# Held-back down-projection for one query tile, a final norm by halves on three engines, deeper rings

### What is the reference?

```python
S, D, INTER = 512, 1024, 2752
x = x + layernorm(attention(layernorm(x)))          # 32 heads, ALiBi, causal
xt = layernorm(x)
g = einsum('th,ih->ti', xt, w_gate.astype(f32)) * s_gate
u = einsum('th,ih->ti', xt, w_up.astype(f32)) * s_up
h = silu(g) * u
y = einsum('ti,hi->th', h, w_down.astype(f32)) * s_down
x = x + layernorm(y)                                # (y - mean) / sqrt(var + 1e-5)
```

### What does the change do?

In the loop the down-projection of token tile 1 is done for inner tiles 0 to 15 only; its last six are done behind the loop, two of them before and four after the last matmuls of token tile 0. For the second half of the columns the order of the inner tiles is turned round. The rings of the down weights and of h go from 3 to 6 buffers, laid over the attention output and other dead buffers. In the final norm VectorE takes the statistics of a half right behind its scaling; token tile 0 is scaled by ScalarE and gets its residual from GpSimd in both halves; token tile 1 is first centred, one half on VectorE and one on ScalarE, while GpSimd makes the inverse root, and VectorE then scales it and adds the residual in one instruction for each half. The reduction of the largest weight magnitude moves ahead of the last two inner tiles and its end (w_peak) behind token tile 0's statistics, and SyncE waits for the stores after its branch instead of ahead of it.

```diff
@@ -45,8 +46,8 @@
-RAW, GU_RING, WD_RING, H_RING = 6, 4, 3, 3
-LAG = 2
+RAW, GU_RING, WD_RING, H_RING = 6, 4, 6, 6
+LAG, LATE = 2, 6
...
+        o_hi_at = cursor[0]
-        h_lo = [sb(f"h_lo{n}", [P, QW], F32R, at=stack_at + 19 * KB + KB * n) for n in range(H_RING)]
+        h_lo = [sb(f"h_lo{n}", [P, QW], F32R, at=wv_at + 24 * KB + KB * n) for n in range(H_RING)]
-        wd_at = [v_at + 8 * KB * GU_RING, v_at + 8 * KB * GU_RING + 4 * KB, wv_at + 24 * KB]
+        wd_at = [v_at + 8 * KB * GU_RING + 4 * KB * n for n in range(EARLY)] + [o_hi_at + 4 * KB * n for n in range(WD_RING - EARLY)]
-        out_shift_ready, out_scaled, out_added = sem("out_shift_ready"), sem("out_scaled"), sem("out_added")
+        out_shift_ready, out_scaled = sem("out_shift_ready"), sem("out_scaled")
+        mean_taken, out_centred = sem("mean_taken"), sem("out_centred")
...
@@ -373,16 +376,18 @@
             sp.dma_start(w_max_row[:], w_max_p[:]).then_inc(w_row_ready, 16)
             for t in range(SLOTS):
                 store_out(0, t)
-            for t in range(SLOTS):
-                sp.wait_ge(out_stored[t], 16 * OH)
             sp.wait_ge(w_peak_ready, 1)
             with sp.If(sp.value_load(w_peak[0:1, 0:1].bitcast(I32), min_val=0) > EXACT_BITS):
+                for t in range(SLOTS):
+                    sp.wait_ge(out_stored[t], 16 * OH)
                 for j in range(IT):
                     load_hidden(1, j)
                 for t in range(SLOTS):
                     store_out(1, t)
                 for t in range(SLOTS):
                     sp.wait_ge(out_stored[t], 2 * 16 * OH)
+            for t in range(SLOTS):
+                sp.wait_ge(out_stored[t], 16 * OH)
         @block.tensor
...
@@ -606,38 +611,44 @@
                                                   stop=(k == len(passes) - 1 and c == KC - 1))
                     mm.then_inc(gu_done, 1)
-            def down(run, tiles, low):
-
-                for t in range(SLOTS):
-                    for n in range(OH):
-                        for j in tiles:
-                            tile, count = run * IT + j, rows_of(j)
-                            if t == 0 and n == 0:
-                                pe.wait_ge(wd_hi_ready, tile + 1)
-                                pe.wait_ge(h_lo_ready, tile + 1)
-                                if low:
-                                    pe.wait_ge(wd_seen, tile + 1)
-                            if j == 0:
-
-                                wait(pe, res_added, OH * t + n + 1)
-                                wait(pe, ffn_out, (run - 1) * SLOTS * OH + OH * t + n + 1)
-                            hi, lo, wh = h_hi[tile % H_RING], h_lo[tile % H_RING], wd_hi[tile % WD_RING]
-                            passes = [(hi, wh), (lo, wh)] + ([(hi, wd_lo[raw_slot(j)])] if low else [])
-                            for k, (hs, ws) in enumerate(passes):
-                                mm = nc.tensor.matmul(o_bank[t][n][:], hs[0:count, t * P:(t + 1) * P],
-                                                      ws[0:count, n * N:(n + 1) * N], start=(j == 0 and k == 0),
-                                                      stop=(j == IT - 1 and k == len(passes) - 1))
-                            if t == SLOTS - 1 and n == OH - 1:
-                                mm.then_inc(down_done, 1)
-                            elif j == IT - 1:
-                                mm.then_inc(out_done, 1)
+            def down(run, t, tiles, low, last=False):
+
+                for n in range(OH):
+                    for j in (tiles[::-1] if n else tiles):
+                        tile, count = run * IT + j, rows_of(j)
+                        if n == 0:
+                            pe.wait_ge(wd_hi_ready, tile + 1)
+                            pe.wait_ge(h_lo_ready, tile + 1)
+                            if low:
+                                pe.wait_ge(wd_seen, tile + 1)
+                        if j == 0:
+
+                            wait(pe, res_added, OH * t + n + 1)
+                            wait(pe, ffn_out, (run - 1) * SLOTS * OH + OH * t + n + 1)
+                        hi, lo, wh = h_hi[tile % H_RING], h_lo[tile % H_RING], wd_hi[tile % WD_RING]
+                        passes = [(hi, wh), (lo, wh)] + ([(hi, wd_lo[raw_slot(j)])] if low else [])
+                        ends = last and j == (tiles[0] if n else tiles[-1])
+                        for k, (hs, ws) in enumerate(passes):
+                            mm = nc.tensor.matmul(o_bank[t][n][:], hs[0:count, t * P:(t + 1) * P],
+                                                  ws[0:count, n * N:(n + 1) * N], start=(j == 0 and k == 0),
+                                                  stop=(ends and k == len(passes) - 1))
+                    if last and (t, n) != (SLOTS - 1, OH - 1):
+                        mm.then_inc(out_done, 1)
+                if t == SLOTS - 1:
+                    mm.then_inc(down_done, len(tiles))
             def hidden_layer(run, low):
                 for j in range(IT):
                     gate_up(run, j, low)
                     if j >= LAG:
-                        down(run, [j - LAG], low)
-                down(run, range(IT - LAG, IT), low)
+                        down(run, 0, [j - LAG], low)
+                        if j - LAG < IT - LATE:
+                            down(run, 1, [j - LAG], low)
+
+                down(run, 0, range(IT - LAG, IT - 1), low)
+                down(run, 1, range(IT - LATE, IT - LATE + 2), low)
+                down(run, 0, [IT - 1], low, True)
+                down(run, 1, range(IT - LATE + 2, IT), low, True)
             for t in range(SLOTS):
                 transpose_y(t)
...
@@ -769,16 +780,16 @@
                 norm = OUT_NORM + SLOTS * run
                 act.wait_ge(ffn_out, SLOTS * OH * run + OH)
-                act.wait_ge(out_shift_ready, SLOTS * run + 1)
+                act.wait_ge(out_shift_ready, run + 1)
                 for n in range(OH):
                     part = res[0][:, n * N:(n + 1) * N]
                     nc.scalar.activation(part, part, ACT.Identity, bias=shift[:, 2, 0:1],
                                          scale=rstd[:, norm % STATS:norm % STATS + 1]).then_inc(out_scaled, 1)
                 act.wait_ge(ffn_out, SLOTS * OH * (run + 1))
-                act.wait_ge(out_shift_ready, SLOTS * (run + 1))
-                nc.scalar.activation(res[1][:, N:DIM], res[1][:, N:DIM], ACT.Identity, bias=shift[:, 2, 1:2],
-                                     scale=rstd[:, (norm + 1) % STATS:(norm + 1) % STATS + 1]).then_inc(out_scaled, 1)
+                act.wait_ge(mean_taken, run + 1)
+                nc.scalar.activation(res[1][:, N:DIM], res[1][:, N:DIM], ACT.Identity,
+                                     bias=shift[:, 2, 1:2]).then_inc(out_centred, 1)
             for t in range(SLOTS):
...
@@ -833,7 +844,7 @@
                 n = norms[0] % STATS
                 for k, half in enumerate(halves):
                     if ready[k]:
-                        dve.wait_ge(*ready[k])
+                        dve.wait_ge(*(ready[k]() if callable(ready[k]) else ready[k]))
                     ins = nc.vector.bn_stats(bn[:, n, k, :], half)
                 link(ins)
                 link(nc.vector.bn_aggr(mean_var[:, n, :], bn[:, n].rearrange("p a s -> p (a s)")))
...
@@ -1017,6 +1028,11 @@
             def hidden_layer(run):
                 for k in range(IT):
                     tile, rows = run * IT + k, rows_of(k)
+                    if run == 0 and k == IT - EARLY:
+
+                        dve.wait_ge(gu_seen, 2 * IT)
+                        dve.wait_ge(wd_seen, IT)
+                        nc.vector.tensor_reduce(w_max_p[:], w_max[:], AX.X, ALU.max).then_inc(w_max_ready, 1)
                     ahead = EARLY if run == 0 else GU_RING - 1
                     if k + ahead < IT:
@@ -1038,44 +1054,37 @@
             def finish(run):
+                def scaled(t, h):
+                    at, done = slice(h * N, (h + 1) * N), SLOTS * OH * run + OH * t + h + 1
+                    if (t, h) != (SLOTS - 1, OH - 1):
+                        dve.wait_ge(out_done, done - run)
+                    else:
+                        dve.wait_ge(down_done, (run + 1) * IT)
+                    nc.vector.tensor_tensor(res[t][:, at], o_bank[t][h][:], sd_row[:, at], ALU.mult).then_inc(ffn_out, 1)
+                    return ffn_out, done
                 dve.wait_ge(x1_ready, SLOTS)
                 for t in range(SLOTS):
                     wait(dve, out_stored[t], 16 * OH * run)
-                    for h in range(OH):
-                        at, done = slice(h * N, (h + 1) * N), SLOTS * OH * run + OH * t + h + 1
-                        if (t, h) != (SLOTS - 1, OH - 1):
-                            dve.wait_ge(out_done, done - run)
-                        else:
-                            dve.wait_ge(down_done, (run + 1) * IT)
```

(57 more changed lines are left out.)

### Where does the old version spend its time?

The page is one execution under the profiler, slowest core; times in us unless marked ns, Lnnn a source line. Parts: engine busy times, 40 slices in busy tenths (PEclk is TensorE's granted clock), DMA queues, the critical chain, the costliest instruction groups (busy, mean ns, idle before and its releaser), DMA issues.

```text
span 394.5 us, 6124 instructions; the slowest of 8 cores (380.1 to 394.5 us)
## 1 busy us (share of the span) xinstructions
PE 353.2 (90%) x2148; PEld 307.9 (78%) x2148; DVE 259.2 (66%) x469; ACT 207.9 (53%) x359; POOL 127.6 (32%) x111
## 2 busy tenths in 40 slices
PE   1699999699999999983999889799999999999980
PEld 1488888598888989772777668599999999999950
DVE  4695017377567577785478737999877777777354
ACT  1522026255563657564669726567676567654312
POOL 0838646456254555557275401400000000000002
PEclk9999999699999999997799969889999999999995
DMA  6940886747274455888475120999999787700002
GB/s 164 347 136 2 223 205 175 240 162 187 70 160 148 114 160 158 255 228 209 143 205 229 50 111 23 334 322 365 321 346 309 256 292 304 242 8 2 0 3 110
DMA packets 27132, 72.16 MB, mean 183 GB/s; under 512 B 5477, under 2 KB 10741, under 8 KB 24406
## 3 DMA queue, kind: packets, MB, share of 16 engines
q1 hardware_dynamic: 27098, 71.73, 58.7%
HBM read 64.38 MB, written 7.42 MB: 182 GB/s over the span
## 4 chain that ended last, share of the span: by engine, by line
PE 71%; DVE 9%; issue 7%; DMA 5%; ACT 4%; POOL 2%; SPq 1%; DVEq 0%; ACTq 0%; POOLq 0%
PE bank L605 22%; PE bank L432 12%; PE bank L627 10%; PE bank L408 9%; PE bank L552 5%; PE bank L533 4%; PE bank L478 3%; PE bank L525 3%; DMA wv_raw<-in_w_v 2%; DVE probs L950 2%; ACT pt_hi L719 2%; DVE bn L837 2%; DMA k_stack<-qk_dram 1%; DMA w_raw<-in_w_qk 1%; DVE o_t L965 1%
## 5 line engine op out<-in xcount | busy, mean ns | idle before, releaser
L972 DVE TENSOR_TENSOR pt_lo<-bank,pt_hi 128x256 fp32r<-128x256 f32 x64 | 35.6, 558 | 38.2 <-ACT pt_hi L719 36.6
L1096 POOL TENSOR_TENSOR rstd<-var_eps,neg_half 128x1 f32<-128x1 f32 x10 | 5.5, 550 | 162.1 <-DVE var_eps L840 162.0
L712 ACT ACTIVATE probs<-probs,neg_max 128x256 f32<-128x256 f32 x64 | 38.2, 613 | 28.4 <-DVE neg_max L950 26.4
L916 DVE TENSOR_REDUCE w_max<-gu_raw 128x1 f32<-128x1024 int32 (+1 forms) x44 | 51.9, 1184 | 0.0
L605 PE MATMUL bank<-yt_hi,gu_hi 128*128 128x256 f32 (+1 forms) x352 | 50.9, 289 | 0.7 <-ACT yt_hi L748 0.7
L605 PE MATMUL bank<-yt_lo,gu_hi 128*128 128x256 f32 (+1 forms) x352 | 50.1, 286 | 0.0
L605 PEld LDWEIGHTS bank<-yt_hi,gu_hi 128*128 128x128 f32 (+1 forms) x352 | 47.8, 195 | 2.6 <-ACT yt_hi L748 1.1
L605 PEld LDWEIGHTS bank<-yt_lo,gu_hi 128*128 128x128 f32 (+1 forms) x352 | 46.1, 193 | 0.0
L950 DVE CUSTOM_DVE_ANT_0 probs<-bank,mask 128x256 f32<-128x256 f32 x64 | 33.1, 552 | 19.4 <-PE bank L525 17.8
L736 ACT ACTIVATE gu_hi<-gu_raw 128x1024 fp32r<-128x1024 int32 (+1 forms) x44 | 44.9, 1029 | 0.0
L1125 POOL TENSOR_TENSOR w_lo<-w_raw,w_hi 128x1024 fp32r<-128x1024 f32 x16 | 38.5, 2404 | 1.3
(11 more groups left out here) (94 smaller groups left out, 718.6 us busy)
## 6 DMA issues: line engine op xcount, KB each, us to landing
gu_raw<-in_w_gu SPq DMA_DIRECT2D x21, 1024.0 KB, 8.4
wd_raw<-in_w_down SPq DMA_DIRECT2D x21, 512.0 KB, 9.6
w_raw<-in_w_qk SPq DMA_DIRECT2D x16, 512.0 KB, 6.0
k_stack<-qk_dram SPq DMA_DIRECT2D x24, 256.0 KB, 5.3
wv_raw<-in_w_v SPq DMA_DIRECT2D x8, 512.0 KB, 8.4
qk_dram<-qk_parts SPq DMA_DIRECT2D x16, 256.0 KB, 2.5
wo_raw<-in_w_out SPq DMA_DIRECT2D x8, 512.0 KB, 7.8
q_stack<-qk_dram SPq DMA_DIRECT2D x24, 128.0 KB
```

Of the source, the lines that this page charges most:

```text
L712: nc.scalar.activation(pr, pr, ACT.Exp, bias=neg_max[:, m % 2, i:i + 1], scale=-1.0).then_inc(exp_done, 1)
L916: nc.vector.tensor_reduce(top, src, AX.XY if w < 2 else AX.X, ALU.max, apply_absolute_value=True).then_inc(seen, 1)
L972: nc.vector.tensor_tensor(pt_lo[n % 2][at], tr_bank[i][:, 0:WIDTH[i]].rearrange("p (j q) -> p j q", q=P), pt_hi[n % 2][at].bitcast(F32), A ...
```

### What were the times without the change?

| what | value |
|---|---|
| cores, shortest and longest span | core 6: 380.1 us at granted clock 0.982; core 4: 394.5 us at 0.951 |
| busy in the span | PE 353.2 us (90%), DVE 259.2 (66%), ACT 207.9 (53%), POOL 127.6 (32%) |
| hidden layer, one inner tile in the chain of waits | PE L605 3.83 us, then PE L627 1.84 us |
| PE busy in 270 to 350 us | 80.0 of 80.0 us, granted clock 1.00 |
| two matmuls of 128 rows of L627, start to start | 0.46 us (377.36, 377.82, 378.27) |
| end of PE's last matmul | 383.51 us |
| one half of a token tile on DVE: scale by sd_row L1051, statistics L837, scale and subtract L1064 | 0.69, 0.64, 0.54 us |
| aggregate L839, epsilon L840 on DVE; inverse root L1096, shift L1103, add L1113 on POOL | 0.21, 0.15; 0.55, 0.26, 1.26 us |
| one store of half a tile | 256 KB, 2.1 us from issue to landing |
| w_peak L1078 on DVE | starts at 389.03 us, 0.27 us |

### What was predicted before the run?

It took TensorE as busy without a gap through the hidden layer and counted only from the last matmuls: 387.1 + 1.9 + 0.3 = 389.3 instead of 394.5 us; 392.55 less 5.2 gave 387.4 us, 8 in 10 between 385.6 and 389.4.

### Faster or slower?

The kernel now needs 0.98% less time.

The changed kernel took 390.46 us (median of 20 executions, 387.9 to 417.64) against 395.93 us for the kernel before, taken again 20 times beside it (391.55 to 422.65). The ratio is 0.9902, with a 95% interval of 0.9876 to 0.9929: 3.9 us less (2.8 to 4.9), faster by 1%. Forecast were 5.2 us less and 387.4 us, counted from a kernel before at 392.55 us. The medians of all twenty lie 5.5 us apart, but the ratio leaves out the executions in which a whole die ran at a lower clock, and it is the ratio that is read here.

A forecast was written before the change was run, and what follows sets the result against it.

The forecast's parts named there:

- Step one: At TensorE's end: eight switches between 64-row and 128-row matmuls before, four after; about 0.8 us less, last matmul near 382.7 us.
- Step two: In the final norm: VectorE ends about 4.4 us behind the last matmul instead of 5.6, near 387.1 us instead of 389.1.
- Step three: At the exit: TensorE's branch leaves the path; 1.9 us for the last store plus 0.3, ending at 389.3 instead of 394.5.
- The forecast's way to the other side: Whole kernel: a slowest core granted 0.02 less clock costs some 9 us, ending near 397 us; slower by over 2% 0.02.

### Why the forecast had the sign and the place right and was too large

**The outcome.** The kernel became 1% faster (ratio 0.9902, 0.9876 to 0.9929), and what the traces show of it is a shorter stretch behind TensorE's last matmul: 10.87 to 9.13 us on average over the cores of one profiled execution, 1.74 us (0.65 in the norm, 1.1 in the exit), with another 0.58 us from the down-projection, 2.3 us together. The forecast said 5.2 us less, 387.4 us; it was 3.9 us less and 390.46 us. Two things lie in the miss. The forecast counted from 392.55 us, the median of three executions, and twenty gave 395.93 us for the same kernel: 0.9902 of 392.55 is 388.7 us, inside the range of 385.6 to 389.4, and the absolute time is outside it. And the gain itself was put 1.3 us too high; in the traces its steps come to 2.3 us, not 5.2. The step that failed is the third, the exit: its term of 2.2 us from VectorE's last operation to the end measured 4.18 us, because the engines' jumps over unused code, moved into the stretch of the stores, slowed the stores.

**Step one, fewer switches of row count: right, a little too large.** The forecast counted eight switches between matmuls of 64 and of 128 rows before and four after, 0.8 us. A pair of matmuls at a switch starts 0.65 us before the next, not 0.46, and that is right; but there were seven before and four after, so 0.58 us: 126.36 to 125.78 us from the first gate matmul to the last down matmul on cores at full granted clock. The deeper rings and the held-back work changed nothing else in that stretch, as forecast (eight matmul groups moved behind the loop and not twelve, as those of the last two inner tiles lay there already).

**Step two, the norm: right but for 0.67 us.** Forecast were 4.4 us from the last matmul to VectorE's last operation on the output; it was 4.95 us, where the kernel before took 5.60. Dealing with token tile 0 under the matmuls worked. (When that kernel's last matmul ended, VectorE was not still in token tile 0's statistics, as the forecast says, but had been scaling token tile 1 for 0.37 us.) The error is one term: two scale-adds at 0.65 us each, 1.3 us, which took 2.08. The forecast's terms add up to 4.1 to 4.2 us and were rounded up to 4.4, which hid a part of it. The first scale-add took 1.42 us, because GpSimd's addition for token tile 0 (381.27 to 382.53 us, both operands in SBUF) ran beside it from its start at 381.66 us. With that addition left out both scale-adds took 0.75 us, and VectorE ended 4.28 us after the last matmul. The Trainium skill states this in "SBUF — State Buffer", section "Who interferes with whom": a VectorE instruction with two SBUF inputs contends with a GpSimd instruction that reads SBUF, one with at most one SBUF input doesn't. This trace agrees with both halves, since the statistics (one input) took 0.69 us beside GpSimd's first addition and 0.70 us alone. The page calls the shared ports an exclusive lock; here the scale-add ended 0.55 us after GpSimd's addition, against 0.75 us for a whole one alone, so a part of it had been done before.

**Step three, the exit: the mechanism was right, the store behind it was mis-sized, and this is the main cause of the small gain.** TensorE's jump over the unused second run did go off the end: it takes 3.78 us and was over at 382.1 us in a span of 388.0. But the forecast then put 1.9 us for the last store and 0.3 us for the end behind VectorE's last operation, read from the kernel before, 2.2 us in all; it was 4.18 us on average, against 5.27 before. Even with no jump at all the stretch is 2.69 us, 0.5 us more than the term: a store lands 2.1 us after its issue in the rows before, not 1.9, and the end comes 0.5 us behind the landing, not 0.3. The rest is that the store's price was read where no engine was jumping. In the changed kernel ScalarE, VectorE and GpSimd read the peak as soon as their sequencers reach it, and jump at 381.4 to 382.5 us, in the middle of the stores; four fetches of instructions fell among the last three stores. On the slowest core one store then took 1.23 us to issue instead of 0.35, and landings took up to 3.4 us instead of 2.1. With the second run and its branches left out, every store on all eight cores was issued in 0.33 to 0.36 us, and it was 2.69 us to the end. With only the old exit put back, the jumps came behind the stores, and the same four stores, just as close together, were issued in 0.33 to 0.36 us and landed in 2.0 to 2.4 us on the slowest core; so their closeness is not the cause. On the kernel before, the new exit alone saved 1.4 us behind the last matmul and made landings just as late. The forecast expected some 3.1 us from the exit (5.27 to 2.2) and 1.1 came (5.27 to 4.18); of the 2.0 us missing the jumps took 1.5 (4.18 less 2.69), and 0.5 lay in the store's and the end's own sizes.

The Trainium skill says in "Runtime: NRT & Kernel Launch", section "Instruction fetch mechanics", that a taken branch to a page of instructions that isn't loaded forces a fetch by DMA before execution can go on. The 3.78 us of TensorE's jump and the lines of the instruction queues agree with it.

**What would have turned the sign.** The forecast's way to the other side was a slowest core with less granted clock, 14.4 us between the fastest and the slowest core of one execution. It didn't turn the comparison, but such spreads are why a single span, or three times, can't be used for a change of 1%: single spans of the slowest core moved by 6.5 us (394.5 to 388.0) where the steps are worth 2.3.

**What stays open.** The steps add up to 2.3 us, and the measured gain is 3.9 us (2.8 to 4.9). The whole change run again gave 3.4 or 2.3 us in the mean span over all cores, by the choice of executions. The altered kernels fit their steps within 0.6 us, with few executions each: that mean fell by 1.8 us with the new exit alone (steps 1.4), by 1.7 us with the whole change but the old exit (1.1), by 3.7 us without the second run (3.8), and by 3.4 us without GpSimd's second addition (3.2). In the repeat of the whole change the mean granted clock over all cores was 0.969 before (8 executions) and 0.975 after (3), so clock is a possible source of the rest. Whether the change gives it, or the comparison was lucky, isn't settled. Nor is it shown which engine's fetch delays the store. The traces tie a slow issue to one fetch: all sixteen issues over 0.9 us began while a 16 KB fetch was moving and ended 0.2 to 0.4 us after it. But no run moved a fetch by itself, and late landings come without slow issues: without GpSimd's second addition the last two stores were issued in 0.33 us, and it was still 3.94 us to the end. A kernel whose jumps wait until the stores have landed wasn't tried.

### What carries over to other kernels?

Work moved off the path still runs, and what it runs into has to be priced: a duration read from a quiet stretch (a store of 2.1 us, a scale-add of 0.75 us) holds only as long as the change leaves that stretch quiet. Before two engines are put side by side, look whether one is GpSimd reading SBUF and the other VectorE with two SBUF operands. A branch over unused code can cost at the end even if it is early, by what its fetches delay (1.5 us here) and not only by the jump itself (3.78 us on TensorE); and a change of 1% is read better from stretches between events on every core than from the slowest core's span.

### What did the runs show of the hardware that was not expected?

- Fetches behind jumps go with delays far beyond their size: with four fetches (0.04 MB in all) among three stores of 256 KB, the stores' landing went from 2.1 to as much as 3.4 us on the slowest core, one issue on SyncE from 0.35 to 1.23 us.
- In the changed kernel's COMPARE_BRANCH rows the conditional jump over the second run takes 3.78 us on TensorE (3.3 to 3.9 us on the other cores) and 0.05 to 0.07 us on the other four engines. On ScalarE the delay shows as a gap behind it: branch at 381.5 us, next instruction at 384.3 us.
- Going from matmuls of 64 rows to 128 rows or back costs 0.2 us each time (pairs 0.65 us apart instead of 0.46).
- VectorE's scale-add beside GpSimd's addition takes 1.42 us instead of 0.75 (on all eight cores); GpSimd's addition keeps its 1.26 us.
